# Attention's probability tiles turned and used in pairs, with fewer and longer slots between them

## The chip, the cores and the metric

The kernel runs on one core of a Trainium2 chip. The time is that of one execution on the device, in microseconds (us); the number given for a kernel is the median of several executions. The engines are named as the profile names them: PE (TensorE, matrix products), PEld (its weight loads), DVE (VectorE), ACT (ScalarE), POOL (GpSimd) and SP (SyncE, which issues transfers).

## What is computed

One layer: a layer norm, attention with 16 query heads over 4 key/value heads (rotary positions with a scale, causal), a mixture of 8 experts of which each token takes 2, and a gated sum. Cut to what matters here:

```python
# x: (4, 1024, 512), float32; 16 heads, 4 key/value heads, head size 128
xn = layernorm(x)
q, k, v = xn @ Wq, xn @ Wk, xn @ Wv            # per head
q, k = rotate_and_scale(q), rotate_and_scale(k)
scores = einsum('bhqd,bhkd->bhqk', q, k) / sqrt(128), causal
out = einsum('bhqk,bhkd->bhqd', softmax(scores), v) @ Wo
g = silu(experts(xn))                          # top 2 of 8 experts
result = x + out * g
```

## The kernel before

Three stages follow one another: the routing (`stage_route`), the experts (`stage_experts`) and attention (`stage_attention`). The change lies in the third alone, which fills the second half of the span.

Attention runs 16 **rounds**, one for each batch (4) and key/value head (4), `it` in the code. A round has 8 **steps**, one for each tile of 128 query rows, `i`. A step works on four things at once: the scores of heads 2 and 3 of row tile `i`; the projections, the rotation and the scores of heads 0 and 1 of the row tile after it; the product of probabilities and values of the row tile before it; and the output projection of the one before that. All products are made of three fp32r products of high and low parts, so each operand is split: ACT writes the high part (`Copy`), DVE the rest (`subtract`).

The probabilities of a row tile are turned and used one **key tile** at a time. For key tile `k` PE turns the four heads' 128x128 blocks into a bank of PSUM (`turn`, L1251, a_ppt), ACT copies them (`keep_p`, L1370, a_pth), DVE subtracts (`keep_p`, L1478, a_ptl), and PE multiplies with the values (`use`, L1263, three products into a_po). a_ppt, a_pth and a_ptl have two buffers each. In step `i` the row tile before has `i` key tiles (8 in step 0).

Between these stand **slots** with the step's other PE work, which `slot_plan` deals out: `q0` to `q3` (the query projection, three products each, L1187), `kv` (keys and values, twelve products, L1202), `s2` and `s3` (scores of heads 2 and 3, L1237, with a mask product L1240; head 2 goes to a_ps0, head 3 to a_ps1), `w0` and `w1` (half of the output projection, L1280). After the last slot come the turning of the next row tile's queries and keys (`turn_qk`, L1213 and L1218), `w2` and `w3`, the last `use`, and the next row tile's scores of heads 0 and 1.

The order on each engine is written out by hand: each engine runs its own `step`, which walks the same plan, and semaphores tie them. ACT and DVE work strictly in the order of their code. Beside `keep_p` they have: the copy of the values `keep_v` (L1348); the rotation `rope_q` and `rope_k` on DVE (L1442, L1446, a_rc and a_rs), the second only after `keep_v`; the maximum of the scores on DVE (L1466, a_nmax) and then their exponential on ACT (L1360, a_prob); the sum's reciprocal (L1471), after which POOL scales the probabilities (L1115); and the splitting of the turned queries and keys (`keep_qk`, L1355 on ACT, L1488 on DVE, a_ktl last), for which the scores of the next row tile wait.

Twice a round weights are split: in step 2 the output projection's (`split_wo`), and in step 6 the next round's query, key and value weights (`split_qkv`, four pieces, L1383 a_wh on ACT and L1502 a_wl on DVE). `weight_slots` puts the first piece in the slot that holds `kv` and each further one a slot later, but never behind the last. In the last five steps of every fourth round and the first three of the next, a block of finished output is gated as well (c is set): DVE and ACT carry some more work there (`mix`, `silu`, `gate`, with table loads on ACT).

Of the kernel before, what the change touches and what calls it, by code (L numbers as in the profile page):

```python
# [839 lines left out]
    return np.stack([cos * scale * root, sin * scale * root, cos / scale, sin / scale]).astype(f32)  # L840


def slot_plan(i, val, cur, nx, wo):

    tiles = 0 if not val else (SEQ_TILES if i == 0 else i)
    slots = max(1, tiles - 1)
    pieces = []
    if nx:
        pieces += [(f"q{d}", 0.68) for d in range(DC)]
    wide = 0.17 * (i + 1) + 0.12  # L850
    early = KV_ASIDE[(i + 1) % SEQ_TILES]
    if nx and early:
        pieces.append(("kv", 1.4))
    if cur:
        pieces.append(("s2", wide))
    if nx and not early:
        pieces.append(("kv", 1.4))
    if cur:
        pieces.append(("s3", wide))
    if wo:  # L860
        pieces += [(f"w{h}", 0.68) for h in range(2)]
    whole = sum(c for _, c in pieces)
    head = min(whole, max(2.0, whole / slots))
    rest = (whole - head) / max(1, slots - 1)
    plan = [[] for _ in range(slots)]
    spent = 0.0
    for name, cost in pieces:
        middle = spent + cost / 2
        k = 0 if middle <= head or slots == 1 else 1 + int((middle - head) / max(rest, 1e-9))
        plan[min(k, slots - 1)].append(name)  # L870
        spent += cost
    return tiles, plan
# [6 lines left out]
def stage_attention(nc, x, wq, wk, wv, wo, tables, out, sc):  # L879
# [15 lines left out]
    with ExitStack() as ctx:  # L895
# [119 lines left out]
        def nx_round(it):  # L1015
            return not (isinstance(it, int) and it == ROUNDS - 1)
# [160 lines left out]
        def _(pe):  # L1177
# [65 lines left out]
            def turn(it, i, k):  # L1243

                r = turns[(i + 1) % STEPS] + k
                if k == 0:
                    pe.wait_ge(normed, 4 * count(it, i) + 4)
                if k >= 2:
                    pe.wait_ge(p_lo, KT * it + tri[i] + k - 1)
                for h in range(GROUP):  # L1250
                    last = nc.tensor.transpose(p_pt[r % 2][:, h * P:(h + 1) * P], prob[i % 2][:, h, k * P:(k + 1) * P],  # L1251
                                               ident[:, :])
                last.then_inc(p_turned, 1)
# [30 lines left out]

            def step(it, i, val=True, cur=True, nx=True, wo=True, c=None):
                tiles, plan = slot_plan(i, val, cur, nx, wo)
                pit, pi = before(it, i)
                wit, wi = before(pit, pi)
                nit, ni = after(it, i)
                m_free = count(it, i) - 2 if wo and begun(it, i, 3) else None  # L1290
                if val:
                    for k in range(min(2, tiles)):
                        turn(pit, pi, k)
                for k, names in enumerate(plan):
                    for d in range(DC):
                        if f"q{d}" in names:
                            q_part(nit, ni, d, m_free)
                    if "kv" in names and KV_ASIDE[ni]:
                        kv(nit, ni)
                    if "s2" in names:  # L1300
                        scores(it, i, 2)
                    if "kv" in names and not KV_ASIDE[ni]:
                        kv(nit, ni)
                    if "s3" in names:
                        scores(it, i, 3)
                    for h in range(2):
                        if f"w{h}" in names:
                            wo_part(wit, wi, h, nx, ni)
                    if k < tiles - 1:
                        use(pit, pi, k)  # L1310
                    if k + 2 < tiles:
                        turn(pit, pi, k + 2)
                if nx:
                    done = KT * pit + tri[pi] if val else None
                    turn_qk(nit, ni, done + tiles - 1 if tiles >= 2 else None, done + tiles if val else None)
                if wo:
                    wo_part(wit, wi, 2, nx, ni)
                    wo_part(wit, wi, 3, nx, ni)
                if val:
                    use(pit, pi, tiles - 1)  # L1320
                if nx:
                    scores(nit, ni, 0)
                    scores(nit, ni, 1)
# [13 lines left out]
        def _(act):  # L1337
# [26 lines left out]
            def keep_p(it, i, k):  # L1364
                n = tri[i] + k
                r = turns[(i + 1) % STEPS] + k
                if n >= 2 or begun(it, 0):
                    act.wait_ge(p_used, KT * it + n - 1)
                act.wait_ge(p_turned, KT * it + n + 1)
                nc.scalar.activation(pth[n % 2][:, :], p_pt[r % 2][:, :], ACT.Copy).then_inc(p_hi, 1)  # L1370
# [24 lines left out]

            def step(it, i, val=True, cur=True, nx=True, wo=True, c=None):
                tiles, plan = slot_plan(i, val, cur, nx, wo)
                pit, pi = before(it, i)
                nit, ni = after(it, i)
                split = weight_slots(plan) if i == STEPS - 2 and nx else [None] * DC  # L1400
                if val:
                    for k in range(min(2, tiles)):
                        keep_p(pit, pi, k)
                if cur:
                    exp(it, i, 1)
                if i == 2 and cur:
                    for h in range(GROUP):
                        split_wo(it, h)
                for k, names in enumerate(plan):
                    if "kv" in names:  # L1410
                        keep_v(nit, ni)
                    if k + 2 < tiles:
                        keep_p(pit, pi, k + 2)
                    if "s2" in names:
                        exp(it, i, 2)
                    if "s3" in names:
                        exp(it, i, 3)
                    for d in range(DC):
                        if split[d] == k and nx_round(it):
                            split_qkv(it + 1, d)  # L1420
                if c is not None:
                    silu(c[0] * STEPS + c[1])
                if nx:
                    keep_qk(nit, ni)
                if val:
                    keep_o(pit, pi)
                if nx:
                    exp(nit, ni, 0)
# [9 lines left out]
        def _(dve):  # L1438
# [89 lines left out]

            def step(it, i, val=True, cur=True, nx=True, wo=True, c=None):
                tiles, plan = slot_plan(i, val, cur, nx, wo)  # L1530
                pit, pi = before(it, i)
                wit, wi = before(pit, pi)
                nit, ni = after(it, i)
                split = weight_slots(plan) if i == STEPS - 2 and nx else [None] * DC
                if val:
                    for k in range(min(2, tiles)):
                        keep_p(pit, pi, k)
                if cur:
                    invert(it, i, 0)
                if i == 2 and cur:  # L1540
                    for h in range(GROUP):
                        split_wo(it, h)
                for k, names in enumerate(plan):
                    if f"q{DC - 1}" in names:
                        rope_q(nit, ni)
                    if "kv" in names and KV_ASIDE[ni]:
                        rope_k(nit, ni)
                    if "s2" in names:
                        maximum(it, i, 2)
                    if "kv" in names and not KV_ASIDE[ni]:  # L1550
                        rope_k(nit, ni)
                    if "s3" in names:
                        maximum(it, i, 3)
                    if k + 2 < tiles:
                        keep_p(pit, pi, k + 2)
                    for d in range(DC):
                        if split[d] == k and nx_round(it):
                            split_qkv(it + 1, d)
                if c is not None:
                    mix(c[0] * STEPS + c[1])  # L1560
                if cur:
                    invert(it, i, 1)
                if nx:
                    keep_qk(nit, ni)
                if wo:
                    accumulate(wit, wi)
                if val:
                    keep_o(pit, pi)
                if nx:
                    maximum(nit, ni, 0)  # L1570
                    maximum(nit, ni, 1)
                if c is not None:
                    gate(*c)
# [45 lines left out]
```

## Time and profile before

| what | us |
|---|---|
| median of 3 runs | 4505.2 (4501.68 to 4507.62) |
| profiled execution, its own time | 4502.14 |
| its span, from first to last instruction | 4500.4 |
| PE busy | 4214.9 (94% of the span) |
| DVE busy | 2419.7 (54%) |
| ACT busy | 1880.0 (42%) |

The profiled execution stands 3 us below the median. The mean granted clock of PE is 0.976 of full speed (1.00 is 2.4 GHz, 0.50 is 1.2 GHz). Rows of a timeline give the start of a group of equal instructions from the span's start, how long they took, the engine, the line, what is written from what, and how many; in square brackets, the time the engine stood idle before and what ended it. PE's products overlap: the distance from one start to the next tells what one costs.

### The profile page before, as it was taken

The numbers are of one execution on the slowest core, as the hardware profiler recorded it, in microseconds if no ns is written. First come the engines' busy times: TensorE is split into PE (matmuls) and PEld (weight loads), VectorE is DVE, ScalarE is ACT, GpSimd is POOL, SyncE is SP. The second block draws the span as 40 slices with busy tenths as digits, with TensorE's granted clock in tenths as the row PEclk, the third lists the DMA queues.
The fourth block names the chain that finished last, engine by engine and source line by source line (L and its number), as shares of the span: only waits on it lengthen the run. The fifth ranks groups of instructions, "written<-read, shape, count | busy, mean of one in ns | idle before, by whom it ended". The sixth has DMA issues, their size and how long they took to land.

```text
span 4500.4 us, 65231 instructions
## 1 busy us (share of the span) xinstructions
PE 4214.9 (94%) x22002; PEld 3627.9 (81%) x22002; DVE 2419.7 (54%) x4342; ACT 1880.0 (42%) x3864; POOL 957.7 (21%) x1324
## 2 busy tenths in 40 slices
PE   4599999999999999999699999999999999999997
PEld 3488888888889999999588887788877888778885
DVE  4434433434444444444366666666666666766666
ACT  2133333333334444444344455444454444554444
POOL 5200000000000000000133333333343333333333
PEclk8699999999999999999899999999999999999999
DMA  4733333333334444444400012100121001210002
GB/s 143 290 110 106 110 112 117 109 115 116 112 116 133 156 136 140 144 152 142 120 24 24 14 49 82 39 15 23 41 89 41 15 24 35 85 50 14 23 18 67
DMA packets 302549, 388.50 MB, mean 86 GB/s; under 512 B 13872, under 2 KB 205360, under 8 KB 302384
## 3 DMA queue, kind: packets, MB, share of 16 engines
q1 hardware_dynamic: 281984, 331.28, 23.0%
q0 software_dynamic: 11520, 37.76, 2.9%
q10 hardware_dynamic: 8880, 17.56, 1.0%
q8 instruction: 67, 1.10, 0.1%
q14 instruction: 98, 0.80, 0.1%
HBM read 327.76 MB, written 58.79 MB: 86 GB/s over the span
## 4 chain that ended last, share of the span: by engine, by line
PE 39%; issue 4%; DVE 4%; ACT 2%; SPq 1%; DMA 0%; POOL 0%; DVEq 0%; ACTq 0%; POOLq 0%
PE a_ps L1237 8%; PE a_po L1263 8%; PE a_pm L1187 6%; PE a_pm L1280 6%; PE a_ppt L1251 5%; PE a_pm L1202 3%; PE a_ps L1202 1%; PE a_ppt L1213 1%; PE a_ps L1240 1%; DVE a_nmax L1466 1%; ACT a_wh L1383 1%; DMA a_yg<-expert_out,a_idx 0%; DVE a_rs L1446 0%; DVE a_wl L1502 0%; DVE a_ptl L1478 0%
## 5 line engine op out<-in xcount | busy, mean ns | idle before, releaser
L709 PE MATMUL e_up<-e_xth,e_up_hi 128*128 128x512 f32 (+1 forms) x2128 | 774.7, 364 | 5.3 <-DVE e_xtl L796 5.3
L709 PE MATMUL e_up<-e_xtl,e_up_hi 128*128 128x512 f32 (+1 forms) x2128 | 774.6, 364 | 0.0
L709 PE MATMUL e_up<-e_xth,e_up_lo 128*128 128x512 f32 (+1 forms) x2128 | 774.1, 364 | 0.0
L803 DVE TENSOR_TENSOR e_h<-e_up,e_gate 128x512 f32<-128x512 f32 (+1 forms) x266 | 167.1, 628 | 1086.8 <-ACT e_gate L757 1086.8
L757 ACT ACTIVATE e_gate<-e_up 128x512 f32<-128x512 f32 (+1 forms) x266 | 145.7, 548 | 1149.0 <-PE e_up L709 1149.0
L1115 POOL TENSOR_SCALAR a_prob<-a_prob,a_recip 128x896 f32<-128x896 f32 (+7 forms) x512 | 397.5, 789 | 990.8 <-DVE a_recip L1471 989.9
L1478 DVE TENSOR_TENSOR a_ptl<-a_ppt,a_pth 128x512 fp32r<-128x512 f32 x576 | 385.7, 686 | 345.1 <-ACT a_pth L1370 306.5
L1370 ACT ACTIVATE a_pth<-a_ppt 128x512 fp32r<-128x512 f32 x576 | 331.3, 596 | 530.7 <-PE a_ppt L1251 530.7
L1360 ACT ACTIVATE a_prob<-a_ps,a_nmax 128x896 f32<-128x896 f32 (+7 forms) x512 | 379.7, 743 | 296.7 <-DVE a_nmax L1466 296.4
L709 PEld LDWEIGHTS e_up<-e_xth,e_up_hi 128*128 128x128 f32 x2128 | 400.0, 188 | 54.8 <-issue 5.5
L709 PEld LDWEIGHTS e_up<-e_xth,e_up_lo 128*128 128x128 f32 x2128 | 400.0, 188 | 48.5
L709 PEld LDWEIGHTS e_up<-e_xtl,e_up_hi 128*128 128x128 f32 x2128 | 399.9, 188 | 44.0
L1466 DVE TENSOR_REDUCE a_nmax<-a_ps 128x1 f32<-128x896 f32 (+7 forms) x512 | 375.2, 750 | 44.3 <-PE a_ps L1240 37.9
L672 POOL COPY e_idx<-slots 128x4 int32 x20 | 4.0, 201 | 1796.0 <-PE e_up L696 1795.2
L721 PE MATMUL e_py<-e_down_hi,e_hth 128*128 128x512 f32 x938 | 368.3, 393 | 10.2 <-DVE e_htl L809 9.0
L721 PE MATMUL e_py<-e_down_hi,e_htl 128*128 128x512 f32 x938 | 367.9, 392 | 0.0
L721 PE MATMUL e_py<-e_down_lo,e_hth 128*128 128x512 f32 x938 | 367.4, 392 | 0.0
L789 DVE TENSOR_TENSOR e_up_lo<-e_raw,e_up_hi 128x512 fp32r<-128x512 f32 x540 | 336.6, 685 | 20.0 <-ACT e_up_hi L743 20.0
L1251 PE MATMUL a_ppt<-a_ident,a_prob 128*128 128x128 f32 x2304 | 329.9, 274 | 6.9 <-issue 5.2
L1237 PE MATMUL a_ps<-a_kth,a_qth 128*128 128x512 f32 (+3 forms) x768 | 283.6, 369 | 46.7 <-DVE a_ktl L1488 46.6
L743 ACT ACTIVATE e_up_hi<-e_raw 128x512 fp32r<-128x512 f32 x540 | 295.2, 622 | 67.8 <-DMA e_raw<-in_L_ffn_w 67.8
L1251 PEld LDWEIGHTS a_ppt<-a_ident,a_prob 128*128 128x128 f32 x2304 | 271.4, 141 | 55.3 <-issue 5.9
(242 smaller groups left out, 8578.4 us busy)
## 6 DMA issues: line engine op xcount, KB each, us to landing
e_raw<-in_L_ffn_w SPq DMA_DIRECT2D x405, 512.0 KB, 3.9
a_raw<-in_L_attn_Wq SPq DMA_DIRECT2D x16, 1024.0 KB, 5.1
a_raw<-in_L_attn_Wo SPq DMA_DIRECT2D x16, 1024.0 KB, 5.3
expert_out<-e_yo ACTq DMA_DIRECT2D x10, 1024.0 KB, 6.0
r_xin<-in_L_attn_x SPq DMA_DIRECT2D x8, 1024.0 KB, 7.5
xn_rows<-r_xn SPq DMA_DIRECT2D x8, 1024.0 KB, 5.2
xt_hi<-r_xth SPq DMA_DIRECT2D x8, 1024.0 KB, 13.2
xt_lo<-r_xtl SPq DMA_DIRECT2D x8, 1024.0 KB, 13.4
```

Source lines behind the costliest of these rows:

```text
L709: last = nc.tensor.matmul(p_up[m % 2][k][:, 0:n], ws[:, m % ROOM, k, d, :], xs[:, d, 0:n], start=(i == 0), stop=(i == 3 * DC - 1))
L721: last = nc.tensor.matmul(p_y[b][:, :], hs[m % 2][:, b * P:(b + 1) * P], ws[:, m % ROOM, :], start=(m == 0 and i == 0), stop=(m == MT - 1 ...
L743: nc.scalar.activation(place(up_hi, down_hi, k, 2 * c + n), halves(k, n), ACT.Copy).then_inc(hi_done[k], 1)
L789: nc.vector.tensor_tensor(place(up_lo, down_lo, k, m), halves(k, n), place(up_hi, down_hi, k, m).bitcast(F32), ALU.subtract).then_inc(lo_d ...
L1115: nc.gpsimd.tensor_scalar(a, a, recip[i % 2][:, h:h + 1], 1.0, ALU.mult, ALU.mult).then_inc(normed, 1)
L1237: last = nc.tensor.matmul(dst[:, a:b], q[:, h, :], k[:, a:b], start=(n == 0), stop=(n == 2 and not diagonal))
L1251: last = nc.tensor.transpose(p_pt[r % 2][:, h * P:(h + 1) * P], prob[i % 2][:, h, k * P:(k + 1) * P], ident[:, :])
L1263: last = nc.tensor.matmul(p_o[:, :], v[:, k, :], p[n % 2][:, :], start=(k == 0 and m == 0), stop=(k == i and m == 2))
L1360: nc.scalar.activation(prob[i % 2][:, h, 0:n], p_s[h % 2][:, 0:n], ACT.Exp, bias=nmax[i % 2][:, h:h + 1], accum_out=total[i % 2][:, h:h + ...
L1370: nc.scalar.activation(pth[n % 2][:, :], p_pt[r % 2][:, :], ACT.Copy).then_inc(p_hi, 1)
L1466: nc.vector.tensor_reduce(nmax[i % 2][:, h:h + 1], p_s[h % 2][:, 0:(i + 1) * P], AX_X, ALU.max, negate=True).then_inc(maxed, 1)
L1478: nc.vector.tensor_tensor(ptl[n % 2][:, :], p_pt[r % 2][:, :], pth[n % 2][:, :].bitcast(F32), ALU.subtract).then_inc(p_lo, 1)
```

## The change

Key tiles are turned and used in pairs: both turns of a pair, a slot, both uses. So there are half as many slots (the first of at least 2.4 instead of 2.0 in the plan's units), and each holds more. ACT's and DVE's `step` follow: the two `keep_p` of the next pair come where one came before.

```diff
+def pair(tiles, j):
+    return range(2 * j, min(2 * j + 2, tiles))
 def slot_plan(i, val, cur, nx, wo):
-    slots = max(1, tiles - 1)
+    slots = max(1, (tiles + 1) // 2)
...
-    head = min(whole, max(2.0, whole / slots))
+    head = min(whole, max(2.4, whole / slots))
...
 # PE's step
-                for k, names in enumerate(plan):
+                last_pair = (tiles + 1) // 2 - 1
+                for k in pair(tiles, 0):
+                    turn(pit, pi, k)
+                for j, names in enumerate(plan):
...
-                    if k < tiles - 1:
-                        use(pit, pi, k)
-                    if k + 2 < tiles:
-                        turn(pit, pi, k + 2)
+                    if j < last_pair:
+                        for k in pair(tiles, j):
+                            use(pit, pi, k)
+                        for k in pair(tiles, j + 1):
+                            turn(pit, pi, k)
...
-                    use(pit, pi, tiles - 1)
+                    for k in pair(tiles, last_pair):
+                        use(pit, pi, k)
 # ACT's step
                     if "kv" in names:
                         keep_v(nit, ni)
-                    if k + 2 < tiles:
-                        keep_p(pit, pi, k + 2)
+                    for k in pair(tiles, j + 1):
+                        keep_p(pit, pi, k)
                     if "s2" in names:
                         exp(it, i, 2)
                     if "s3" in names:
                         exp(it, i, 3)
                     for d in range(DC):
-                        if split[d] == k and nx_round(it):
+                        if split[d] == j and nx_round(it):
                             split_qkv(it + 1, d)
 # DVE's step: the same two edits, with keep_p behind the maxima of the slot
```

The plan of the slots, for the steps where it changes (worked out from `slot_plan`):

| step | before | after |
|---|---|---|
| 0 | q0 q1 q2; q3; (empty); kv; s2 s3; w0; w1 | q0 to q3; kv; s2 s3; w0 w1 |
| 4 | q0 to q3; s2 kv; s3 w0 w1 | q0 to q3 s2; kv s3 w0 w1 |
| 5 | q0 q1 q2; q3 s2; kv s3; w0 w1 | q0 to q3; s2 kv; s3 w0 w1 |
| 6 | q0 q1 q2; q3 s2; kv; s3; w0 w1 | q0 to q3; s2 kv; s3 w0 w1 |
| 7 | q0 q1 q2; q3; s2; kv; s3; w0 w1 | q0 to q3; s2; kv s3; w0 w1 |

How this moves instructions is seen best in step 6, the step with `split_qkv`. On ACT, the middle of this step before, from the exponential of head 2 (it reads a_ps0) to that of head 3 (a_ps1):

```order
L1360 ACTIVATE a_prob0,a_total0<-a_ps0,a_nmax0 128x896
...
L1348 ACTIVATE a_vr1<-a_pm 128x128
...
L1370 ACTIVATE a_pth1<-a_ppt1 128x512
...
L1383 ACTIVATE a_wh<-a_raw 128x768
...
L1370 ACTIVATE a_pth0<-a_ppt0 128x512
...
L1360 ACTIVATE a_prob0,a_total0<-a_ps1,a_nmax0 128x896
L1383 ACTIVATE a_wh<-a_raw 128x768 x3
```

The same place on ACT now:

```order
L1355 ACTIVATE a_vr1<-a_pm 128x128
...
L1377 ACTIVATE a_pth1<-a_ppt1 128x512
...
L1377 ACTIVATE a_pth0<-a_ppt0 128x512
...
L1367 ACTIVATE a_prob0,a_total0<-a_ps0,a_nmax0 128x896
...
L1390 ACTIVATE a_wh<-a_raw 128x768
...
L1367 ACTIVATE a_prob0,a_total0<-a_ps1,a_nmax0 128x896
L1390 ACTIVATE a_wh<-a_raw 128x768 x3
```

The exponential of head 2 has moved from ahead of the copy of the values to behind the copies of key tiles 4 and 5, and the first piece of the weights has moved behind it.

On DVE, the same step before, from the maximum of head 2 on:

```order
L1466 TENSOR_REDUCE a_nmax0<-a_ps0 128x1
...
L1478 TENSOR_TENSOR a_ptl0<-a_ppt0,a_pth0 128x512
L1442 TENSOR_TENSOR a_rc<-a_pm,a_rot 128x128
L1446 TENSOR_TENSOR a_rs<-a_pm,a_rot 128x128
...
L1478 TENSOR_TENSOR a_ptl1<-a_ppt1,a_pth1 128x512
...
L1502 TENSOR_TENSOR a_wl<-a_raw,a_wh 128x768
...
L1466 TENSOR_REDUCE a_nmax0<-a_ps1 128x1
...
L1478 TENSOR_TENSOR a_ptl0<-a_ppt0,a_pth0 128x512
```

And now:

```order
L1472 TENSOR_REDUCE a_nmax0<-a_ps0 128x1
L1448 TENSOR_TENSOR a_rc<-a_pm,a_rot 128x128
L1452 TENSOR_TENSOR a_rs<-a_pm,a_rot 128x128
...
L1484 TENSOR_TENSOR a_ptl1<-a_ppt1,a_pth1 128x512
...
L1484 TENSOR_TENSOR a_ptl0<-a_ppt0,a_pth0 128x512
...
L1508 TENSOR_TENSOR a_wl<-a_raw,a_wh 128x768
...
L1472 TENSOR_REDUCE a_nmax0<-a_ps1 128x1
```

The first piece of the weights still stands ahead of head 3's maximum, and key tile 5 now stands ahead of both.

On PE, the slot with `s2` and `s3` in step 0, before:

```order
L1251 MATMUL a_ppt1<-a_ident,a_prob1 128x128 x4
...
L1237 MATMUL a_ps0<-a_kth,a_qth 128x128
...
L1240 MATMUL a_ps1<-a_mask_r,a_ident_r 128x128
...
L1263 MATMUL a_po<-a_pth0,a_vh 128x512
```

And now:

```order
L1256 MATMUL a_ppt0<-a_ident,a_prob1 128x128 x4
L1256 MATMUL a_ppt1<-a_ident,a_prob1 128x128 x4
...
L1242 MATMUL a_ps0<-a_kth,a_qth 128x128
...
L1245 MATMUL a_ps1<-a_mask_r,a_ident_r 128x128
...
L1268 MATMUL a_po<-a_pth0,a_vh 128x512
```

The turn of the tile that is used first behind the slot (a_ppt0) stood a slot earlier before; now only the other turn and this slot lie between it and its use.

## Rows read from the trace of the kernel before

**Rows 1.** The page's first part: busy time, share of the span, instructions.

```profile
PE 4214.9 (94%) x22002; PEld 3627.9 (81%) x22002; DVE 2419.7 (54%) x4342; ACT 1880.0 (42%) x3864; POOL 957.7 (21%) x1324
```

**Rows 2.** PE's waits, 2200 to 4500 us: total us, times, longest.

```profile
PE a_ps L1237 <- DVE a_ktl L1488: 46.6, 36, 4.2
PE a_pm L1280 <- DVE a_rs L1446: 27.9, 29, 1.6
PE a_po L1263 <- DVE a_ptl L1478: 22.0, 23, 1.9
```

**Rows 3.** Timeline of PE, step 6 of round 5.

```profile
3017.94 1.04 PE L1251 MATMUL a_ppt<-a_ident,a_prob 128*128 128x128 f32 x8
3018.74 0.48 PE L1187 MATMUL a_pm<-a_wh,a_xth 128*128 128x512 f32 x1
...
3020.89 0.39 PE L1263 MATMUL a_po<-a_pth,a_vh 128*128 128x512 f32 x1
...
3026.63 0.40 PE L1263 MATMUL a_po<-a_pth,a_vh 128*128 128x512 f32 x1
...
3027.33 0.60 PE L1251 MATMUL a_ppt<-a_ident,a_prob 128*128 128x128 f32 x4
...
3036.88 0.49 PE L1237 MATMUL a_ps<-a_kth,a_qth 128*128 128x512 f32 x1 [1.75 <-DVE a_ktl L1488]
...
3039.92 0.27 PE L1251 MATMUL a_ppt<-a_ident,a_prob 128*128 128x128 f32 x1
```

**Rows 4.** Timeline of ACT, the same step.

```profile
3027.97 0.60 ACT L1370 ACTIVATE a_pth<-a_ppt 128x512 fp32r<-128x512 f32 x1 [0.82 <-PE a_ppt L1251]
3028.46 0.84 ACT L1383 ACTIVATE a_wh<-a_raw 128x768 fp32r<-128x768 f32 x1
...
3031.33 1.01 ACT L1360 ACTIVATE a_prob<-a_ps,a_nmax 128x896 f32<-128x896 f32 x1 [0.28 <-DVE a_nmax L1466]
...
3032.32 2.31 ACT L1383 ACTIVATE a_wh<-a_raw 128x768 fp32r<-128x768 f32 x3
```

**Rows 5.** Timeline of DVE, the same step.

```profile
3029.33 0.96 DVE L1502 TENSOR_TENSOR a_wl<-a_raw,a_wh 128x768 fp32r<-128x768 f32 x1
3030.21 1.08 DVE L1466 TENSOR_REDUCE a_nmax<-a_ps 128x1 f32<-128x896 f32 x1
...
3033.19 2.69 DVE L1502 TENSOR_TENSOR a_wl<-a_raw,a_wh 128x768 fp32r<-128x768 f32 x3 [1.30 <-ACT a_wh L1383]
```

**Rows 6.** Timeline of PE, step 6 of round 7, where output is gated.

```profile
3298.02 0.50 PE L1263 MATMUL a_po<-a_pth,a_vh 128*128 128x512 f32 x1 [0.72 <-DVE a_ptl L1478]
...
3316.50 0.79 PE L1237 MATMUL a_ps<-a_kth,a_qth 128*128 128x512 f32 x1 [4.15 <-DVE a_ktl L1488]
...
3322.11 1.21 PE L1251 MATMUL a_ppt<-a_ident,a_prob 128*128 128x128 f32 x8
```

**Rows 7.** Busy time by stretches; behind POOL the granted clock, DMA share, GB/s.

```profile
3316.40:3322.20 5.80, 5.70 (x15) 4.57 (x16) 2.39 (x3) 2.21 (x3) 0.19 (x1) 0.50 0.00 0
```

**Rows 8.** Timeline of PE, start of step 3 of round 8.

```profile
3396.76 1.26 PE L1251 MATMUL a_ppt<-a_ident,a_prob 128*128 128x128 f32 x8 [2.73 <-issue]
3397.68 0.78 PE L1187 MATMUL a_pm<-a_wh,a_xth 128*128 128x512 f32 x1
...
3400.81 0.46 PE L1187 MATMUL a_pm<-a_wl,a_xth 128*128 128x512 f32 x1
```

**Rows 9.** Timeline of PE, step 0 of round 6, then the last step 0.

```profile
3068.84 0.30 PE L1237 MATMUL a_ps<-a_kth,a_qth 128*128 128x128 f32 x1
...
3069.76 0.45 PE L1263 MATMUL a_po<-a_pth,a_vh 128*128 128x512 f32 x1
...
4466.95 0.60 PE L1251 MATMUL a_ppt<-a_ident,a_prob 128*128 128x128 f32 x4
...
4469.02 0.50 PE L1263 MATMUL a_po<-a_pth,a_vh 128*128 128x512 f32 x1 [0.34 <-DVE a_ptl L1478]
```

**Rows 10.** Timeline of PE, step 3 of round 6.

```profile
3110.96 0.58 PE L1202 MATMUL a_pm<-a_wh,a_xth 128*128 128x256 f32 x1 [0.45 <-DVE a_rs L1446]
```

More of the change, by code:

```diff
@@ L1290, in step @@
                 m_free = count(it, i) - 2 if wo and begun(it, i, 3) else None
-                if val:
-                    for k in range(min(2, tiles)):
-                        turn(pit, pi, k)
-                for k, names in enumerate(plan):
+                last_pair = (tiles + 1) // 2 - 1
+                for k in pair(tiles, 0):
+                    turn(pit, pi, k)
+                for j, names in enumerate(plan):
                     for d in range(DC):
@@ L1400, in step @@
                 split = weight_slots(plan) if i == STEPS - 2 and nx else [None] * DC
-                if val:
-                    for k in range(min(2, tiles)):
-                        keep_p(pit, pi, k)
+                for k in pair(tiles, 0):
+                    keep_p(pit, pi, k)
                 if cur:
@@ L1408, in step @@
                         split_wo(it, h)
-                for k, names in enumerate(plan):
+                for j, names in enumerate(plan):
                     if "kv" in names:
                         keep_v(nit, ni)
-                    if k + 2 < tiles:
-                        keep_p(pit, pi, k + 2)
+                    for k in pair(tiles, j + 1):
+                        keep_p(pit, pi, k)
                     if "s2" in names:
@@ L1534, in step @@
                 split = weight_slots(plan) if i == STEPS - 2 and nx else [None] * DC
-                if val:
-                    for k in range(min(2, tiles)):
-                        keep_p(pit, pi, k)
+                for k in pair(tiles, 0):
+                    keep_p(pit, pi, k)
                 if cur:
@@ L1542, in step @@
                         split_wo(it, h)
-                for k, names in enumerate(plan):
+                for j, names in enumerate(plan):
                     if f"q{DC - 1}" in names:
@@ L1553, in step @@
                         maximum(it, i, 3)
-                    if k + 2 < tiles:
-                        keep_p(pit, pi, k + 2)
+                    for k in pair(tiles, j + 1):
+                        keep_p(pit, pi, k)
                     for d in range(DC):
-                        if split[d] == k and nx_round(it):
+                        if split[d] == j and nx_round(it):
                             split_qkv(it + 1, d)
```

## The prediction

> **What bounds the kernel now.** Begin with the page's busy shares: PE is busy 94% of the span, DVE 54%, ACT 42% [rows 1]. So what the change can give or take is PE's idle time in attention, and the next view is the list of PE's waits there. Its three large items are the scores waiting for the split keys (a_ktl, 46.6 us), the output projection waiting for the rotation (a_rs, 27.9 us) and the use of a probability tile waiting for its low part (a_ptl, 22.0 us) [rows 2]. Only the last is a wait between turn and use, the place the change rewrites. Part of it stands at the start of step 3, where a round of the loop begins and DVE itself starts late; no slot cures that. The first item has its place in step 6, where the new weights are split.
>
> So the third view is the timeline of that step, on three engines, in a round without gating (there are 12 such with a split, and 3 with gating: rounds 3, 7 and 11; the last round has no split). Take the first turn, at 3017.94, as zero. PE gets to the next row tile's scores at 18.94, after 1.75 us of idleness [rows 3]. What was late is a chain that winds between ACT and DVE: the first weight piece is copied on ACT and subtracted on DVE, then comes the maximum of head 3, its exponential, three weight copies, three subtractions, then the split of queries and keys [rows 4, 5]. Each link starts within 1.3 us of the one before it, and PE is hidden nowhere in it.
>
> **Turns in pairs cost PE nothing.** Eight turns take 0.80 us from first start to the next product [rows 3], and no product or turn is added or dropped. PE's work is the same; only waits can move the time.
>
> **Step 6: the chain gets longer.** Up to the turn of key tile 4 PE now does what it did before plus one more use. That turn stood at 3027.33 - 3017.94 = 9.39; a use costs 0.70 (3026.63 to 3027.33); so it comes at 10.09 [rows 3]. Before, head 2's exponential was long done by then. Now ACT's code puts it behind the copies of key tiles 4 and 5, and the first weight piece behind that. With the distances that the rows show:
> - copy of tile 4, 0.64 after its turn (27.33 to 27.97): 10.73; copy of tile 5, 0.49 later: 11.22; exponential of head 2, 0.49 later: 11.71
> - first weight copy, 0.99 later (as 31.33 to 32.32): 12.70; its subtraction, 0.87 later (28.46 to 29.33): 13.57
> - maximum of head 3, behind it on DVE, 0.88 later: 14.45; exponential, 1.12 later (30.21 to 31.33): 15.57
> - three weight copies, 0.99 later: 16.56; first subtraction, 0.87 later: 17.43
> - scores of the next row tile, 3.69 later (33.19 to 36.88): 21.12 [rows 3 to 5].
>
> That is 2.18 us later than 18.94. PE has nothing to fill it, as the step's products up to there are the same; its idleness grows from 1.75 to about 3.9. In 12 rounds: **+26.2 us**. In rounds 3, 7 and 11 the same chain already stands later, because the first use of the step waits 0.72 for DVE [rows 6]; with four projections in the first slot instead of three (one part is three products of 0.23, 0.7 in all [rows 3]) that wait goes, so I take 2.18 - 0.7 = 1.5, three times: **+4.4 us**.
>
> **What the longer stall does to the clock.** After the 4.15 us stall of round 7 the granted clock is 0.50, 1.2 GHz, for the stretch behind it [rows 7], and from the first scores to the next turn 5.61 us pass (3316.50 to 3322.11) where the undisturbed step needs 3.04 (3036.88 to 3039.92) [rows 3, 6]: 2.57 us lost. After a stall of 2.73 us the eight products behind it start over 3.13 us (3397.68 to 3400.81) where 0.23 each and 0.09 for the first make 1.7, so 1.4 lost, and 0.1 in the turn before [rows 3, 8]: 1.5. After the 1.75 us stalls the rows show full pace. A stall of 3.9 is nearest to 4.15, and I take 2.57, in 12 rounds: **+30.8 us**. Its bounds are nothing, as after 1.75 us, and half as much again.
>
> The Trainium skill (TensorE: Matmul & The Clock Gate, section Terms) puts the penalty at the throttled time times the missing share of the pulses. Applied to the 5.8 us stretch of 0.50 in round 7 that is 2.9 us, an estimate; by it the term would be 35 us and not 31. The trace has 2.57 at that place, and the sum goes by the trace.
>
> **A short slot in step 0.** From the start of a turn to the first use behind it at least 2.07 us pass when PE waits for it (4466.95 to 4469.02), for copy and subtraction [rows 9]. The slot with both scores of step 0 lasts 0.92 (3068.84 to 3069.76), the two turns ahead of it 0.80: 1.72 [rows 3, 9]. PE now waits some 0.3 us there, 15 times: **+4.5 us**. All other slots last at least the 1.4 us of a projection of keys or of two parts, so 2.2 with their turns, and cost nothing.
>
> **What is won.** In step 3 the keys' product waits 0.45 us for the rotation, in seven rounds [rows 10]; the second use now stands ahead of it and fills this: **-3.2 us**. In the gated rounds the first use of steps 5, 6 and 7 waits about as long as the 0.72 of the row [rows 6], 12 x 0.72 = 8.6 us in four rounds; the longer first slot covers that. But step 6 has its part booked above, step 5 ends in a wait for ACT's chain (exponential, table load, gate), which its later `s3` makes longer by about 0.5, and only a part in steps 7 and 0 stays. I take **-2.5 us**, between 0 and -8.6. Step 2 only moves one use behind `w3`, with nothing waiting for it.
>
> **The end.** The last step 0 has no filler behind its first slot. Before, PE waited 0.34 three times [rows 9]. Now a pair waits 2.07 - 0.80 = 1.27, twice (the third pair has `w2` and `w3` ahead of it): 2.5 - 1.0 = 1.5, and the step before it, with both scores in its first slot, gives back some of this: **+1 us**, bounds 0 and 2.
>
> **Sum.** 26.2 + 4.4 + 30.8 + 4.5 - 3.2 - 2.5 + 1.0 = +61 us on the profiled execution's 4502.1, so 4563; its median stands 3 above it: **4566 us**, slower by 1.4%.
>
> **Rivals.**
> - The clock stays up, or falls for a short while only. For it: 1.75 us stalls leave it alone, and the stalls become one by one 3.9, not 4.15. Against: even 2.73 brought it down. Without the clock 61 - 31 = +30, 4535 us; at the 1.5 of the shorter stall 18 instead of 31, 4553. Chance of the first 10%, the second lies within the forecast's case.
> - The clock suffers more: the stalls of rounds 3, 7 and 11 grow from 4.15 to over 5 and those of all rounds spill into step 7. At half as much again, 15 x 1.3 = +19: 4585. Chance 10%.
> - It gets faster: the chain of step 6 is not what PE waits for, because ACT has room enough. This needs head 3's exponential to start no later than about 13.4 from the step's start, as now, so head 2's would have to run while tile 4 is being turned. Then the won waits alone count: -3.2 - 8.6 and some of the 22.0 us: about -12, 4493. Against it stands ACT's written order. It decides if the exponentials turn out to start before the copies of tiles 4 and 5. Chance 4%.
> - Nothing measurable: gains in the gated steps and losses in step 6 cancel. It needs a chain only 0.8 us longer and a steady clock: 4505. Chance 3%.
> - The forecast (both terms of step 6): 73%.
>
> Range: from 4533 (no loss to the clock) to 4585. Faster by over 0.2% (about the least that a measurement of this kernel tells from no change) 4%, within 0.2% 3%, slower by over 0.2% 93%.
>
> **What would show it.** In the profile after: in step 6 of the ungated rounds, PE idle 3.5 to 4.3 us before the next row tile's scores, head 2's exponential behind two copies on ACT, and the wait for a_ktl near 46.6 + 26 + 4 = 77 us in the list; granted clock 0.50 behind each such stall, 5.6 us for the scores of heads 0 and 1; uses in step 0 waiting 0.3; the 0.45 in step 3 gone. I am wrong if the exponential of head 3 in step 6 starts much before 15.6, or if the products behind the stall keep their 0.23 us.

## The result and the profile after

The changed kernel takes 4565.11 us (median of 4 runs, 4561.22 to 4567.03) against 4503.44 for the kernel before in the same session: ratio 1.0137, 95% interval 1.0119 to 1.0154, so slower by 1.4%. Its profiled execution has a span of 4565.3 us, 64.9 more than before, and a mean granted clock of 0.968 instead of 0.976.

The page's first part, of the kernel after:

```profile
PE 4243.0 (93%) x22002; PEld 3653.6 (80%) x22002; DVE 2413.6 (53%) x4342; ACT 1864.0 (41%) x3864; POOL 953.1 (21%) x1324
```

PE has the same 22002 instructions as in [rows 1] and is busy 28.1 us longer, for the most part because products behind longer stalls run at a slower clock, as the rows below show. The other 36.8 us of the span are waits. PE's waits in attention, of the kernel after (2200 to 4570 us; total, times, longest):

```profile
PE a_ps L1242 <- DVE a_ktl L1494: 86.7, 40, 6.3
PE a_pm L1285 <- DVE a_rs L1452: 28.6, 31, 1.6
...
PE a_po L1268 <- DVE a_ptl L1484: 13.3, 13, 1.9
PE a_ppt L1256 <- issue: 11.1, 4, 3.1
```

Against [rows 2] the wait between turn and use (a_ptl) has fallen from 22.0 to 13.3 us. The wait for the split keys has risen from 46.6 to 86.7, of which 33 of the 40 us are in step 6. Where it stands is seen in the timeline of PE, step 6 of round 5, kernel after; here the step's first turn is at 3038.94:

```profile
3038.94 1.04 PE L1256 MATMUL a_ppt<-a_ident,a_prob 128*128 128x128 f32 x8
...
3049.02 1.04 PE L1256 MATMUL a_ppt<-a_ident,a_prob 128*128 128x128 f32 x8
...
3060.04 0.79 PE L1242 MATMUL a_ps<-a_kth,a_qth 128*128 128x512 f32 x1 [3.92 <-DVE a_ktl L1494]
3060.63 0.63 PE L1242 MATMUL a_ps<-a_ktl,a_qth 128*128 128x512 f32 x1
...
3065.64 0.55 PE L1256 MATMUL a_ppt<-a_ident,a_prob 128*128 128x128 f32 x3
```

The turn of key tiles 4 and 5 comes at 10.08 from the step's start, the scores at 21.10 behind 3.92 us of idleness, the next step's turn at 26.70. ACT in the same step, kernel after:

```profile
3047.82 0.28 ACT L1355 ACTIVATE a_vr<-a_pm 128x128 f32<-128x128 f32 x1 [2.13 <-PE a_pm L1207]
3049.66 1.09 ACT L1377 ACTIVATE a_pth<-a_ppt 128x512 fp32r<-128x512 f32 x2 [1.56 <-PE a_ppt L1256]
3050.63 1.01 ACT L1367 ACTIVATE a_prob<-a_ps,a_nmax 128x896 f32<-128x896 f32 x1
...
3051.61 0.85 ACT L1390 ACTIVATE a_wh<-a_raw 128x768 fp32r<-128x768 f32 x1
3054.49 1.01 ACT L1367 ACTIVATE a_prob<-a_ps,a_nmax 128x896 f32<-128x896 f32 x1 [2.03 <-DVE a_nmax L1472]
...
3055.49 2.30 ACT L1390 ACTIVATE a_wh<-a_raw 128x768 fp32r<-128x768 f32 x3
```

And DVE:

```profile
3052.50 0.96 DVE L1508 TENSOR_TENSOR a_wl<-a_raw,a_wh 128x768 fp32r<-128x768 f32 x1 [0.92 <-ACT a_wh L1390]
3053.37 1.08 DVE L1472 TENSOR_REDUCE a_nmax<-a_ps 128x1 f32<-128x896 f32 x1
3056.35 2.69 DVE L1508 TENSOR_TENSOR a_wl<-a_raw,a_wh 128x768 fp32r<-128x768 f32 x3 [1.90 <-ACT a_wh L1390]
```

ACT stands idle for 1.56 us between the copy of the values and key tile 4, although head 2's maximum has been taken by then; its exponential waits in line behind both key tiles. Then each engine waits for the other: DVE 0.92 for the first weight piece, ACT 2.03 for head 3's maximum, DVE 1.90 for the next weight pieces. From the start of the step the links stand at 11.69 (exponential of head 2), 12.67, 13.56, 14.43, 15.55, 16.55, 17.41 and 21.10, where the prediction had 11.71, 12.70, 13.57, 14.45, 15.57, 16.56, 17.43 and 21.12.

The stall and what follows it, kernel after, by stretches: first round 5, then round 1 (length; busy time and instructions of PE, PEld, DVE, ACT and POOL; the granted clock; DMA's share and GB/s):

```profile
3056.10:3060.00 3.90, 0.02 (x1) 0.00 (x0) 3.65 (x7) 2.82 (x6) 0.67 (x1) 0.86 0.01 2
3060.10:3065.60 5.50, 5.50 (x14) 4.34 (x15) 2.23 (x3) 1.20 (x2) 1.23 (x2) 0.50 0.54 194
3065.80:3069.00 3.20, 3.20 (x20) 2.80 (x19) 2.59 (x4) 2.18 (x4) 0.08 (x1) 1.00 0.00 0
...
2471.40:2475.20 3.80, 0.00 (x0) 0.00 (x0) 3.64 (x7) 2.73 (x6) 0.66 (x1) 1.00 0.01 2
2475.30:2479.80 4.50, 4.50 (x13) 3.61 (x14) 2.24 (x3) 0.23 (x1) 1.24 (x2) 0.63 0.66 233
```

In round 5 the scores run at 1.2 GHz for 5.5 us: the twelve score products start mostly 0.43 us apart, where 0.23 is the distance in a step that is not disturbed. From the first score to the next step's turn 5.60 us pass instead of 3.04. Round 1 has the same stall of 3.92 us, but there the clock stays up through the stall and is 0.63 on average over the scores, and they take 4.62 us.

Laid side by side by steps, from turn to turn, the 64.9 us of the two spans fall apart so:

| where | us |
|---|---|
| step 6, twelve ungated rounds (21.98 before; 25.6 to 26.7 after) | +48.3 |
| of this the later start of the scores, 12 x 2.17 | +26.0 |
| of this the slower clock behind it | +22.3 |
| step 6, three gated rounds (27.9 before; 29.1 to 29.4 after) | +4.0 |
| gated steps 3 to 5, 7, 0 and 1 | +3.6 |
| step 0, ungated, 12 x 0.33 (18.45 to 18.78) | +4.0 |
| steps 2 and 3, ungated, and gated step 2 | -1.2 |
| steps 4, 5 and 7, ungated | +1.2 |
| last round's step 7 and the end | +2.7 |
| ahead of attention's first step | +2.3 |

The last line lies outside the part that was changed. Steps 2 and 3 hold waits at the loop's start that move from one profiled execution to the next. Summed over the ungated rounds, these two steps stand 6.8 us below to 8.1 us above the kernel before in the profiles of the experiments below, and 4.8 above it in one that leaves them as they were. So the -1.2 of that line of the table can't be told from no change.

### The profile page after: what moved, and what is told of

It reads as the page before. It is cut to its first block, busy times and chain, and to the rows that moved or that the text cites. A ratio compares the mean times of both kernels' runs of the same rounds, so it can differ in the third digit from the quotient of the medians.

```text
span 4565.3 us, 65171 instructions
## 1 busy us (share of the span) xinstructions
PE 4243.0 (93%) x22002; PEld 3653.6 (80%) x22002; DVE 2413.6 (53%) x4342; ACT 1864.0 (41%) x3864; POOL 953.1 (21%) x1324
## 4 chain that ended last, share of the span: by engine, by line
PE 40%; issue 4%; DVE 4%; ACT 3%; DMA 1%; SPq 1%; POOL 0%; DVEq 0%; ACTq 0%; POOLq 0%
PE a_ps L1242 8%; PE a_po L1268 8%; PE a_pm L1192 7%; PE a_pm L1285 6%; PE a_ppt L1256 5%; PE a_pm L1207 3%; PE a_ps L1207 1%; PE a_ppt L1218 1%; DVE a_nmax L1472 1%; ACT a_prob L1367 1%; PE a_ps L1245 1%; DVE a_ptl L1484 1%; DMA a_yg<-expert_out,a_idx 1%; ACT a_wh L1390 0%; ACT a_pth L1377 0%
## 5 line engine op out<-in xcount | busy, mean ns | idle before, releaser
L1484 DVE TENSOR_TENSOR a_ptl<-a_ppt,a_pth 128x512 fp32r<-128x512 f32 x576 | 372.3, 683 | 357.9 <-ACT a_pth L1377 327.6
L1377 ACT ACTIVATE a_pth<-a_ppt 128x512 fp32r<-128x512 f32 x576 | 315.4, 595 | 541.6 <-PE a_ppt L1256 541.5
L1242 PE MATMUL a_ps<-a_kth,a_qth 128*128 128x512 f32 (+3 forms) x768 | 292.6, 381 | 87.3 <-DVE a_ktl L1494 86.7
L1256 PE MATMUL a_ppt<-a_ident,a_prob 128*128 128x128 f32 x2304 | 307.8, 275 | 13.4 <-issue 11.1
## 6 DMA issues: line engine op xcount, KB each, us to landing
xt_lo<-r_xtl SPq DMA_DIRECT2D x8, 1024.0 KB, 13.4
```

What stands on the lines that cost most here:

```text
L1242: last = nc.tensor.matmul(dst[:, a:b], q[:, h, :], k[:, a:b], start=(n == 0), stop=(n == 2 and not diagonal))
L1484: nc.vector.tensor_tensor(ptl[n % 2][:, :], p_pt[r % 2][:, :], pth[n % 2][:, :].bitcast(F32), ALU.subtract).then_inc(p_lo, 1)
```

## Experiments

**Step 6 alone put back.** The changed kernel, with a helper that gives step 6 its old slots and order and leaves the others paired:

```diff
+PAIRED = [0, 1, 2, 3, 4, 5, 7]
...
-    slots = max(1, (tiles + 1) // 2)
+    slots = max(1, (tiles + 1) // 2) if i in PAIRED else max(1, tiles - 1)
...
-    head = min(whole, max(2.4, whole / slots))
+    head = min(whole, max(2.4 if i in PAIRED else 2.0, whole / slots))
...
 # PE, ACT and DVE ask the helper which key tiles come in a slot
```

> The changed kernel with step 6 alone put back to single key tiles and its old five slots; all other steps stay paired. Theory A (the loss is the chain of weight pieces and exponentials in step 6, plus the clock behind its stall): step 6 goes back from 25.6 to 26.7 us to 21.98 in the twelve ungated rounds and by 1.2 to 1.5 us in three gated ones, so 52 us less than the changed kernel, about 4513 us, some 10 above the kernel before. Theory B (pairing costs in every step alike): one of seven paired steps is undone, so some 9 us less, about 4556.

Measured: 4508.06 us against 4499.92 for the kernel before (10 and 13 runs), ratio 1.0017, interval 1.0007 to 1.0026. Six steps of a round then still have the new order (step 1, with one key tile, is the same in both), and of the 1.4% only 0.17% is left: some 8 us above the kernel before, where 10 were expected. In the profile step 6 is at 21.97 us and the stall at 1.75. The row of it, PE, step 6 of round 5:

```profile
3036.31 0.49 PE L1255 MATMUL a_ps<-a_kth,a_qth 128*128 128x512 f32 x1 [1.75 <-DVE a_ktl L1507]
```

**Step 6 alone paired**, the same code with another list:

```diff
+PAIRED = [6]
```

> The kernel before with step 6 alone paired. Theory A: 52 us more than before, about 4555, the stall ahead of the scores 3.92 us instead of 1.75. Theory B: some 9 us more, about 4512.

Measured: 4554.25 us, ratio 1.0118, interval 1.0101 to 1.0135. That is 53 us more, where theory A expected 52 and theory B 9. With both runs theory B falls: one step of eight carries 53 of the 62 us. Its row, PE, step 6 of round 5:

```profile
3056.66 0.49 PE L1255 MATMUL a_ps<-a_kth,a_qth 128*128 128x512 f32 x1 [3.92 <-DVE a_ktl L1507]
```

**Head 2's exponential first.** The changed kernel, ACT's step:

```diff
+                    if "s2" in names and i == STEPS - 2:
+                        exp(it, i, 2)
                     if "kv" in names:
                         keep_v(nit, ni)
                     for k in pair(tiles, j + 1):
                         keep_p(pit, pi, k)
-                    if "s2" in names:
+                    if "s2" in names and i != STEPS - 2:
                         exp(it, i, 2)
```

> The changed kernel; in step 6 ACT computes the exponential of head 2 ahead of the copies of the values and of key tiles 4 and 5, instead of behind them. Theory A (the weight copies queue behind that exponential): every link from the first weight copy on starts 0.98 us earlier, the stall ahead of the scores is 2.9 us instead of 3.9, 15 times, and the clock falls for the shorter time more often: 15 to 20 us less than the changed kernel, about 4548. Rival (DVE's queue, not ACT's, holds the chain): the stall stays 3.9 and the time 4565.

Measured: 4541.26 us, ratio 1.0089, interval 1.0072 to 1.0106; some 22 us less than the changed kernel by the two ratios. The stall is 2.93 to 2.94 in all twelve ungated rounds, as worked out, and 5.34 instead of 6.33 in the gated ones. ACT, step 6 of round 5, and then PE of the same step:

```profile
3039.67 1.01 ACT L1367 ACTIVATE a_prob<-a_ps,a_nmax 128x896 f32<-128x896 f32 x1 [1.86 <-DVE a_nmax L1474]
...
3040.67 0.27 ACT L1355 ACTIVATE a_vr<-a_pm 128x128 f32<-128x128 f32 x1
3041.78 1.09 ACT L1377 ACTIVATE a_pth<-a_ppt 128x512 fp32r<-128x512 f32 x2 [0.84 <-PE a_ppt L1256]
3042.75 0.85 ACT L1390 ACTIVATE a_wh<-a_raw 128x768 fp32r<-128x768 f32 x1
```

```profile
3051.17 0.50 PE L1242 MATMUL a_ps<-a_kth,a_qth 128*128 128x512 f32 x1 [2.93 <-DVE a_ktl L1496]
```

The exponential fills the idle time that it had been waiting behind, and the first weight piece follows the key tiles at once. So one line's place in ACT's order is worth 15 x 0.98 us; the rival, DVE's queue as the sole holder, is out. It is not the whole of the 2.17 us: the rest of the added chain, the later turn of key tile 4 and the copy of key tile 5 ahead of the weights, is still there. The time fell by a little more than the 15 to 20 us expected: step 6 is 21.0 us shorter in sum over all rounds, of which 14.7 are the stall and the rest the clock.

**Products of no use in the stall.** The changed kernel, PE's step:

```diff
                 if nx:
+                    if i == STEPS - 2:
+                        pe.wait_ge(exped, 4 * count(nit, ni) - 1)
+                        for _ in range(12):
+                            nc.tensor.matmul(p_s[0][:, 0:512], ident_r[:, :], woh[:, 0, :], start=True, stop=True)
                     scores(nit, ni, 0)
```

> The changed kernel with twelve products of no use (identity by a piece of the output weights, into the bank that the scores of head 0 then overwrite) ahead of the scores at the end of step 6, inside the stall; the result is unchanged. Theory A (part of the loss is the clock that falls in the stall): the twelve take 2.8 us of the 3.9, the scores start as late as before at 21.1 us, but at full pace, and step 6 takes 24.15 us instead of 26.0 on average in twelve rounds: 22 us less, about 4543; in the three gated rounds, where 3.5 of 6.3 us stay idle, it falls as now. Rival (the slow products behind the stall have another cause than idleness): nothing changes, 4565, or the twelve are slow themselves and the time grows.

Measured: 4541.5 us, ratio 1.0091, interval 1.0074 to 1.0108. PE does more and the kernel is some 21 us faster. PE in step 6 of round 5, and the granted clock of the scores:

```profile
3049.76 2.90 PE L1332 MATMUL a_ps<-a_woh,a_ident_r 128*128 128x512 f32 x12
3053.78 0.50 PE L1242 MATMUL a_ps<-a_kth,a_qth 128*128 128x512 f32 x1 [1.11 <-DVE a_ktl L1498]
```

```profile
3053.60:3056.80 3.20, 3.02 (x14) 2.50 (x15) 2.54 (x4) 0.01 (x1) 1.55 (x2) 1.00 0.69 253
```

The scores start at 21.03 from the step's start, as late as in the changed kernel, but at full clock, and step 6 takes 24.08 us in every ungated round. So a third of the loss is not the wait itself but the clock that comes down with it, as expected. Transfers aren't what slows the products: DMA moves 253 GB/s here at full pace, and moved 194 in the slow stretch of the changed kernel. In the gated rounds, where 3.5 us stay idle, the expectation held only in part: behind this stall the scores lose 1.46 and 1.44 us in rounds 3 and 11, and nothing in round 7. The stall and the scores of round 7:

```profile
3334.80:3338.20 3.40, 0.00 (x0) 0.00 (x0) 2.26 (x7) 2.21 (x6) 1.77 (x2) 1.00 0.00 0
3338.30:3341.30 3.00, 3.00 (x14) 2.46 (x15) 2.34 (x3) 0.97 (x2) 0.13 (x1) 1.00 0.00 0
```

**Step 0 put back as well.** The first experiment's code with

```diff
+PAIRED = [1, 2, 3, 4, 5, 7]
```

> The changed kernel with steps 0 and 6 both put back to single key tiles. Theory (the short slot with both scores of step 0 costs some 0.3 us a round): step 0 takes 18.45 us instead of 18.78 in the ungated rounds, 4 us less in all than with step 6 alone put back, about 1.0008 of the kernel before. Rival (the 0.33 us come from elsewhere than the slots of step 0): step 0 stays 18.78.

Measured: 4504.49 us against 4502.81, ratio 1.0006, interval 0.9997 to 1.0015. In the profile step 0 is back at 18.45 us in the ungated rounds, so the cost is that of step 0's slots; the total (0.0006 against 0.0017) moves the right way but the two intervals overlap, and by the total alone it is inconclusive.

**The chain taken apart, paired.** The changed kernel, step 6 on ACT, with head 2's exponential ahead of the copy of the values as above, and:

```diff
+                spread = i == STEPS - 2 and nx and nx_round(it)
...
                     if "kv" in names:
                         keep_v(nit, ni)
+                        if spread:
+                            split_qkv(it + 1, 0)
                     for k in pair(tiles, j + 1):
                         keep_p(pit, pi, k)
+                    if "kv" in names and spread:
+                        for d in range(1, DC):
+                            split_qkv(it + 1, d)
...
-                    for d in range(DC):
-                        if split[d] == j and nx_round(it):
-                            split_qkv(it + 1, d)
 # DVE: piece 0 behind rope_k, piece 1 behind head 3's maximum, pieces 2 and 3 behind the last keep_p
```

> The changed kernel with another order in step 6 on ACT and DVE: the exponential of head 2 first, the first weight piece right behind the copy of the values, the other three right behind the copies of key tiles 4 and 5 and so ahead of head 3's exponential; on DVE the first subtraction ahead of key tiles 4 and 5. Theory (the stall ahead of the scores is only this chain): it all but goes, 3.9 us to 0.1 to 0.6, and with it the fall of the clock; step 6 takes about 20.3 us instead of 26.0 in twelve rounds and 24 instead of 29.2 in three gated ones. Some 85 us less than the changed kernel and 23 less than the kernel before, ratio about 0.995. Rival (ACT and DVE have not enough time in this step whatever the order): the stall stays at 1.7 us or above and the time at or above that of the kernel before.

Measured: 4486.18 us, ratio 0.9964, interval 0.9952 to 0.9977, so faster than the kernel before. Step 6 takes 20.66 us in the ungated rounds, and the stall is 0.43. In the gated rounds it is 24.9 to 25.9 where 24 was expected: a stall of 2.82 to 2.84 stays there, and the clock falls behind it in all three, at a cost of 2.56 us in two rounds and 1.57 in one. The gain on the changed kernel is some 78 us by the ratios, where 85 were expected.

**The chain taken apart, unpaired.** The kernel before with the pieces moved in the same way (three of them behind the copy of key tile 4 alone), head 2's exponential where it was:

> The kernel before, unpaired, with the weight pieces of step 6 moved in the same way: the first behind the copy of the values, the other three behind the copy of key tile 4. Theory: the 1.75 us stall goes in twelve rounds, 21 us, and in three gated rounds the stall shrinks by about 2 us, 3 with the clock: 30 us less than the kernel before, ratio about 0.993, and some 7 to 10 us less than the paired kernel with the same order, as pairing costs that much in the other steps. Rival (pairing helps once the chain is out of the way): the paired one is the faster of the two.

Measured: 4466.66 us (4465.19 to 4471.46), ratio 0.9926, interval 0.9912 to 0.9940. That is 33 us less than the kernel before, where 30 were expected. It beats both kernels and the paired one with the corresponding order, so the rival falls: with the chain out of the way, pairing is still the slower form. The distance between the two is 17 us by the ratios, where 7 to 10 were expected. Step 6 alone accounts for 13 of them in the profiles: 0.66 in each ungated round and 5.1 in the three gated ones, a part that the expectation had not counted. ACT in step 6 of round 5 (first turn at 3004.49), then PE:

```profile
3013.42 0.28 ACT L1348 ACTIVATE a_vr<-a_pm 128x128 f32<-128x128 f32 x1
3013.57 0.85 ACT L1383 ACTIVATE a_wh<-a_raw 128x768 fp32r<-128x768 f32 x1
3014.52 0.60 ACT L1370 ACTIVATE a_pth<-a_ppt 128x512 fp32r<-128x512 f32 x1
3015.01 2.30 ACT L1383 ACTIVATE a_wh<-a_raw 128x768 fp32r<-128x768 f32 x3
3017.22 0.59 ACT L1370 ACTIVATE a_pth<-a_ppt 128x512 fp32r<-128x512 f32 x1
3017.70 1.01 ACT L1360 ACTIVATE a_prob<-a_ps,a_nmax 128x896 f32<-128x896 f32 x1
```

```profile
3021.28 0.39 PE L1263 MATMUL a_po<-a_pth,a_vl 128*128 128x512 f32 x1
3021.51 0.42 PE L1237 MATMUL a_ps<-a_kth,a_qth 128*128 128x512 f32 x1
```

All four weight copies now run without a gap around the copy of key tile 4, ahead of key tile 5 and of head 3's exponential, where [rows 4] had three of them behind that exponential. The scores follow the last use with no wait. Step 6 takes 20.0 us instead of 21.98. In the gated rounds a stall of 2.14 to 2.16 us stays. The clock holds behind it in rounds 3 and 11 and falls in round 7, at a cost of 1.57 us:

```profile
3295.00:3297.10 2.10, 0.00 (x0) 0.00 (x0) 0.99 (x4) 2.08 (x5) 1.89 (x2) 1.00 0.00 0
3297.10:3301.70 4.60, 4.57 (x14) 3.62 (x15) 2.32 (x3) 1.36 (x2) 0.11 (x1) 0.63 0.00 0
```

## Why the prediction held, and where it missed

- **What bounds the kernel, and that pairing costs PE nothing in itself.** Held: 12096 attention instructions in both, and the steps that gained or lost no wait (7, 5, 1) agree within 0.06 us in the ungated rounds, but for two single ones (0.18 and 0.23).
- **The longer chain of step 6, +26.2 us.** Held: 12 x 2.17 = 26.0, link by link within 0.03 us. The first two experiments show that the step is the place, the third that head 2's place in ACT's order makes 0.98 of the 2.17. The other two parts, the turn of key tile 4 that comes 0.69 later and the copy of key tile 5 with its 0.49, are read from the rows; no run takes them apart. The two versions with the pieces spread show that in the ungated rounds ACT and DVE had the time for them all along.
- **The gated step 6, +4.4.** Held: +4.0, the clock included. The stall there grew by the whole 2.18 us, from 4.15 to 6.33; as the wait of 0.72 is gone, the scores start 1.49 later.
- **The wait for a_ktl, near 77 us.** Too low: 86.7. The ungated step 6 gives the 26. In the gated rounds the stall of step 6 grew by 6.5 in sum and not 4, and step 5 waits 1.55 instead of 0.29, four times; smaller waits of steps 3 and 7 come on top. Part of this only takes the place of waits ahead of the first use.
- **The clock, +30.8.** The cause is shown by the products of no use; the size was too large by 8.5 us. The sum took 2.57 us for each round, from the stall of 4.15. In the changed kernel the same stall of 3.92 costs 2.56 us in three of twelve rounds, 2.28 in one and 1.45 to 1.60 in the other eight; mean 1.86. What failed is the step from the length of the stall to its price: that 3.9 is nearest to 4.15 said nothing. The row of 2.73 us of idleness with its 1.5 was the better guide for most rounds. Also the granted clock was not 0.50 behind each such stall, as forecast, but 0.63 on average over the scores in most.
- **The rule beside it.** The Trainium skill (TensorE: Matmul & The Clock Gate, section Terms) puts the penalty at the throttled time times the missing share of the pulses. Applied to round 5's rows above it gives 0.14 x 3.9 + 0.50 x 5.5 = 3.3 us, an estimate, where the trace has 2.56; in round 1 it gives 0.37 x 4.5 = 1.7, an estimate, where the trace has 1.58. The trace agrees closely where the clock falls behind the stall's end. In round 5 it fell before, and PE has no products in the stall that it could slow down.
- **The short slot of step 0, +4.5.** Held: 12 x 0.33 = 4.0 in the ungated rounds; the three gated ones got 0.4 shorter instead. PE in step 0 of round 13, kernel after, from the turns to the first use:

```profile
4115.40 1.03 PE L1256 MATMUL a_ppt<-a_ident,a_prob 128*128 128x128 f32 x8
4117.41 0.50 PE L1268 MATMUL a_po<-a_pth,a_vh 128*128 128x512 f32 x1
```

  These are 2.01 us, against the 2.07 of [rows 9].
- **Step 3, -3.2.** The 0.45 us of [rows 10] is gone. What it brought can't be told: in the sum of steps 2 and 3 it is lost among the waits at the loop's start, two of which now stand ahead of the turn (about 3.1 us each), and these move by more than 3.2 us between executions.
- **The gated rounds, -2.5: wrong in sign, +3.6.** I booked what the longer first slot wins and looked for what is given back in step 5 alone (0.6 us there, as said about 0.5). Step 3 gives back more than that, 0.7 in each of four rounds. Its second use now stands ahead of the projection of keys, so this and head 3's scores come 0.7 later; behind head 3's maximum DVE mixes the gathered rows, ACT passes them through its table, and only then come queries and keys. A wait that was not there before, PE, step 3 of round 7, kernel after:

```profile
3283.93 0.49 PE L1242 MATMUL a_ps<-a_kth,a_qth 128*128 128x512 f32 x1 [0.49 <-DVE a_ktl L1494]
```

  The place is shown: in the run with step 6 alone paired these four steps 3 take what they took before, within 0.03 us. Why the keys come late there is read from the profile and was not tested by a run.
- **The end, +1.** Measured +2.7, outside its bounds of 0 and 2. The last step 0 costs 1.2 more, near the 1.5 forecast; the step before it costs 1.5 more instead of giving something back: in the last round's step 7 both scores fall into the first slot and the second is empty, and uses wait 1.04 and 0.33 us there; I had taken that step for a small gain.
- **The total.** The sum was +61 and the spans differ by 64.9. The clock was 8.5 too high, and against it stand the gated rounds (6 too low), the end (1.7), step 4 (0.1 us a round that I left out) and 2.3 us ahead of attention that are not the change's. The won waits of steps 2 and 3 came 2 us short. So the total is nearer than its terms are, and that it met the median within 1 us is luck.
- **The rivals.** A steady clock would have given 4535: excluded by the granted 0.50. The premise of the rival with the larger loss came true, the gated stalls reach 6.33 us, but the scores behind them lose 2.2 to 2.5 us, no more than before. The faster case hung on head 3's exponential at 13.4 us or before; it came at 15.55.

## What to carry to other kernels

When a loop's order is changed on several engines, follow the longest chain between two in-order engines link by link in the step where extra work sits; that step can hold nearly all of the result, here 53 of 62 us in one of eight. Work that no one waits for soon (weights for the next round) belongs in the idle time ahead of an operation that waits for another engine, not behind it: that alone was worth 0.7%. And price a PE stall of three or four microseconds as a range with what the clock takes afterwards, here 37 to 65% on top of the wait's 3.9 us.

## What the runs showed of the hardware

The loss behind a stall is not fixed by its length. The table has the stalls ahead of the scores of step 6 and what these scores then took beyond 3.04 us, up to the next step's turn:

| stall, us | where | loss, us |
|---|---|---|
| 1.75 | kernel before, and the runs with steps 6, or 0 and 6, put back; 36 cases | none |
| 2.14 to 2.16 | unpaired with the chain taken apart, gated | none twice, 1.57 |
| 2.82 to 2.84 | paired with the chain taken apart, gated | 2.56 twice, 1.57 |
| 2.93 | head 2's exponential first | 1.3 to 1.6 in ten rounds, 2.56 in one, none in one |
| 3.5 | products of no use, gated | 1.44, 1.46, none once |
| 3.92 | changed kernel | 1.45 to 1.60 in eight rounds, 2.28, 2.56 three times |
| 3.92 | step 6 alone paired | 1.40 to 1.58 in nine rounds, 2.32, 2.42, 2.56 |
| 4.15 | kernel before, gated | 2.54 to 2.56 three times |
| 4.15 | step 6 put back, gated | 1.57, 1.58, 1.33 |
| 4.15 | steps 0 and 6 put back, gated | 2.56, 1.35, 1.57 |
| 5.34 | head 2's exponential first, gated | 2.56, 1.69, 1.82 |
| 6.3 | changed kernel, gated | 2.54, 2.24, 2.45 |
| 6.3 | step 6 alone paired, gated | 2.56, 1.93, 1.82 |

The same stall of 4.15 us costs 1.3 or 2.6 us within one execution. In the two rounds shown above, a loss of 2.56 goes with a clock that had already fallen in the stall (0.86 on average over it), one of 1.58 with a clock that was still up at its end. What decides between them no run here shows.

And PE can be made faster by giving it more to do: 192 products of no use, 12 in each of 16 steps 6, took some 21 us off, although the last round's twelve had no stall to stand in and cost 1.4 us.
